# First group projected in ten pieces, and a new order of groups and tail steps in the last chunk

**Profiler page.** How to read it: one execution, slowest core, us unless ns; L and a number is a source line. 1 busy time by engine, 2 the same in 40 slices (tenths; PEclk the granted TensorE clock), 3 DMA queues, 4 the chain that set the end, 5 groups by cost and what they waited for, 6 DMA issues and landing times.

```text
span 679.0 us, 13277 instructions
## 1 busy us (share of the span) xinstructions
PE 603.9 (89%) x4576; PEld 480.6 (71%) x4576; DVE 507.1 (75%) x960; ACT 385.3 (57%) x965; POOL 347.1 (51%) x462
## 2 busy tenths in 40 slices
PE   5799899999998999999989999999697899996672
PEld 4678788878886888778766666877476677775461
DVE  4586778776877777757787777689587879998655
ACT  2256565665565556654655666465647566558731
POOL 1354445434443344325443334368678567898644
PEclk9799999999999999989999999999989989998875
DMA  6665564656343544445243442235523336442001
GB/s 186 153 158 155 142 152 113 187 152 150 90 115 91 134 109 100 109 131 126 64 108 80 113 108 63 64 93 122 145 63 94 94 99 148 116 119 78 31 26 37
DMA packets 72609, 75.00 MB, mean 110 GB/s; under 512 B 29272, under 2 KB 51547, under 8 KB 72543
## 3 DMA queue, kind: packets, MB, share of 16 engines
q1 hardware_dynamic: 72270, 73.51, 43.4%
q10 hardware_dynamic: 272, 0.66, 0.3%
HBM read 23.78 MB, written 7.61 MB: 46 GB/s over the span
## 4 chain that ended last, share of the span: by engine, by line
PE 57%; DVE 22%; issue 7%; ACT 5%; POOL 4%; DMA 3%; SPq 1%; POOLq 0%; DVEq 0%; ACTq 0%
PE pj L500 22%; PE s_ps L537 12%; DVE rope_p L707 8%; PE pt_ps L553 6%; PE misc L500 5%; PE pv_ps L568 4%; DVE neg_max L711 3%; ACT prob L1008 2%; DMA rope_s<-rope_p 2%; DVE fstats L732 2%; PE misc L606 2%; PE s_ps L545 1%; DVE o_turn L719 1%; DVE d_w L820 1%; POOL q_sb L1186 1%
## 5 line engine op out<-in xcount | busy, mean ns | idle before, releaser
L1186 POOL TENSOR_TENSOR q_sb<-rope_p,rope_s 128x512 f32<-128x512 f32 x124 | 160.5, 1295 | 193.6 <-DMA rope_s<-rope_p 133.8
L707 DVE TENSOR_TENSOR rope_p<-pj,rope_sb 128x1024 f32<-128x1024 f32 (+1 forms) x176 | 200.4, 1140 | 71.6 <-PE pj L500 69.8
L1008 ACT ACTIVATE prob<-s_ps,neg_max 128x128 f32<-128x128 f32 x512 | 146.8, 373 | 62.9 <-DVE neg_max L711 62.6
L500 PE MATMUL pj<-x_hi,w_hi 128*128 128x512 f32 (+1 forms) x352 | 151.0, 429 | 9.5 <-DVE x_lo L775 6.4
L1016 ACT COPY prob_t<-pt_ps 128x512 f32<-128x512 f32 x128 | 75.2, 587 | 129.1 <-PE pt_ps L553 128.2
L537 PE MATMUL s_ps<-k_sb,q_sb 128*128 128x128 f32 x992 | 137.0, 282 | 5.1 <-POOL q_sb L1186 5.0
L500 PE MATMUL pj<-x_lo,w_hi 128*128 128x512 f32 (+1 forms) x352 | 135.9, 386 | 0.0
L500 PE MATMUL pj<-x_hi,w_lo 128*128 128x512 f32 (+1 forms) x352 | 135.3, 384 | 0.0
L537 PEld LDWEIGHTS s_ps<-k_sb,q_sb 128*128 128x128 f32 x992 | 125.2, 194 | 14.0 <-issue 9.6
L711 DVE TENSOR_REDUCE neg_max<-s_ps 128x4 f32<-128x512 f32 x128 | 87.1, 680 | 14.7 <-PE s_ps L545 12.5
L553 PE MATMUL pt_ps<-id_f,prob 128*128 128x128 f32 x512 | 79.5, 279 | 11.4 <-ACT prob L1008 11.3
(11 more groups left out here) (180 smaller groups left out, 844.7 us busy)
## 6 DMA issues: line engine op xcount, KB each, us to landing
rope_s<-rope_p SPq DMA_DIRECT2D x288, 128.0 KB, 2.3
v_sb<-v_dram SPq DMA_DIRECT2D x32, 136.0 KB, 2.9
y<-x_steps SPq DMA_DIRECT2D x16, 256.0 KB, 3.1
out<-d_w SPq DMA_DIRECT2D x15, 256.0 KB, 2.6
x_in<-xt_steps SPq DMA_DIRECT2D x8, 320.0 KB, 3.4
rope_s<-rope_p SPq DMA_DIRECT2D x32, 80.0 KB, 2.1
x_in<-xt_steps SPq DMA_DIRECT2D x8, 288.0 KB, 3.3
rope_s<-rope_p SPq DMA_DIRECT2D x32, 72.0 KB, 2.3
```

Source lines behind the costliest of these rows:

```text
L500: last = mm(o, w(a, k), x(b, k), start=(k == 0 and n == 0), stop=(k == KT - 1 and n == 2))
L707: v.tensor_tensor(rope_p[:, job % RB, :, 0:n], bank[:, None, 0:n].broadcast_to([P, 2, n]), rope_sb[:, :, lo:hi], ALU.mult).then_inc(rope_m ...
L1008: last = sc.activation(prob[:, quad % 2, u, :], s_ps[quad % 2][:, u * KEYS:(u + 1) * KEYS], ACT.Exp, bias=neg_max[:, quad % 4, u:u + 1], s ...
L1186: gp.tensor_tensor(dst, c, s, ALU.add).then_inc(rope_add, 1)
```

**Starting point.**

| what | value |
|---|---|
| median of 3 runs | 676.71 us (676.29 to 676.99) |
| profiled execution, its own time | 680.83 us |
| its span | 679.0 us |
| PE busy | 603.9 us (89%) |
| VectorE (DVE) busy | 507.1 us (75%) |
| ScalarE (ACT) busy | 385.3 us (57%) |
| GpSimd (POOL) busy | 347.1 us (51%) |
| mean granted TensorE clock | 0.961 |

**Computes.**

```python
def _L0_attn_ref(x, wq, wk, wv, wo):      # x: (4, 1024, 256)
    q = apply_rope((x @ wq).reshape(B, S, 16, 128), cos, sin)
    k = apply_rope((x @ wk).reshape(B, S, 4, 128), cos, sin)
    v = (x @ wv).reshape(B, S, 4, 16)
    ...
    scores = einsum('bhqd,bhkd->bhqk', q, k) / sqrt(128) + mask
    return einsum('bhqk,bhkd->bhqd', softmax(scores), v) @ wo

def _L0_ffn_ref(x, ...):
    x_norm = layer_norm(x, in_gamma, in_beta)
    thought = x_norm[:, -1, :] @ agg_w + agg_b
    for _ in range(4):
        t = gelu(layer_norm(thought, pn_gamma, pn_beta) @ d1_w + d1_b)
        thought = thought + (t @ d2_w + d2_b)
    broadcast = (thought @ bc_w + bc_b)[:, None, :]
    gate = sigmoid(x @ gate_w + gate_b)
    return layer_norm(x + gate * broadcast, out_gamma, out_beta)

x = layernorm(x + _L0_attn_ref(x, ...))
x = layernorm(x + _L0_ffn_ref(x, ...))
```

**Modification.** The columns at which a projection of keys is cut move from 288 to 352. The first group is projected in ten pieces: keys and 256 columns of each head, then the rest of each; four PSUM banks are used in turn, and each piece has one swap DMA issued by SyncE and one by ScalarE. The rotation table, the weights and the value weights are loaded in another order and in parts, and the second group's weights are requested and split later. The scores of the first quad wait for five pieces. In the last chunk the first two quads of groups 1, 2 and 3 come first, then the second two of group 1, then those of groups 2 and 3 in turn; the last group's keys get a place of their own in `x_in`. The epilogue's steps of the first two token tiles stand earlier, as do the final stages FX0, FA0 and FB0 of the last chunk. The matmuls that put the tokens and the gate's bias into PSUM are taken out of `product` and issued before it. In other chunks the token splits XT0 and XT1 stand at other places.

```diff
-KSPLIT = EXT + 192
+KSPLIT = EXT + 256
...
+PIECES = [("K", 0, KSPLIT)] + [(n, EXT, KSPLIT) for n in range(REP)] + [("E", KSPLIT, XW)] + [(n, KSPLIT, XW) for n in range(REP)]
...
-    return stage * len(PJOBS) - max(stage - BARE, 0)
+    return stage * len(PJOBS) - max(stage - BARE, 0) + len(PIECES) - len(PJOBS)
...
-                NCH * GROUPS - 3: {(0, "A"): (1, 2), (0, "B"): (1, 3), (1, "A"): (2, "K"), (1, "B"): (2, 0), (2, "A"): (2, 1), (2, "B"): (2, 2), (3, "A"): (2, 3)},
+                NCH * GROUPS - 3: {(0, "A"): (1, 2), (0, "B"): (1, 3), (1, "A"): (2, "K"), (1, "B"): (2, 0), (2, "A"): (2, 1), (2, "B"): (2, 2), (2, "C"): (2, 3)},
...
-WHERE = [(quad // 4, quad % 4) for quad in range(NCH * 16 - 8)]
-WHERE += [(stage, m) for stage in (NCH * GROUPS - 2, NCH * GROUPS - 1) for m in (0, 1)]
+WHERE = [(quad // 4, quad % 4) for quad in range(NCH * 16 - 12)]
+WHERE += [(stage, m) for stage in range(NCH * GROUPS - 3, NCH * GROUPS) for m in (0, 1)]
+WHERE += [(NCH * GROUPS - 3, m) for m in (2, 3)]
 WHERE += [(stage, m) for m in (2, 3) for stage in (NCH * GROUPS - 2, NCH * GROUPS - 1)]
...
-PREPARE = {(8, "A"): ["XT0"], (8, "C"): ["XT1"], (10, "C"): ["V0"], (11, "C"): ["V1"]}
+PREPARE = {(7, "A"): ["XT0"], (9, "A"): ["XT1"], (10, "C"): ["V0"], (11, "C"): ["V1"]}
...
-OWN_LAST = {(12, "B"): ["OT0"], (13, "A"): ["OP0"], (13, "B"): ["BN0"], (14, "A"): ["NM0"], (14, "B"): ["X1T0", "ET"], (14, "C"): ["EP"], (15, "A"): ["G0", "EB"]}
+OWN_LAST = {(10, "B"): ["OT0"], (11, "A"): ["OP0"], (11, "B"): ["BN0"], (12, "A"): ["NM0"], (12, "C"): ["X1T0"], (13, "B"): ["G0"],
+            (14, "B"): ["ET"], (15, "A"): ["EP"], (15, "C"): ["EB"]}
...
-              "E7": {(15, "C"): "FX0"}}
+              "E7": {(14, "A"): "FX0", (14, "B"): "FA0", (15, "B"): "FB0"}}
...
+        k_last, k_last_front = x_in[:, 0, 0:LINE], x_in[:, 1, 0:FRONT]
...
+        first_banks = pj + pt_ps
+
+        def piece_at(n):
+
+            what, lo, hi = PIECES[n]
+            slot, at = (0, 0) if what in ("K", "E") else (1 + what // 2, what % 2 * (KSPLIT - EXT))
+            return slot, slice(at, at + hi - lo)
...
-        turn_banks, y_banks, x1_banks, z_banks = (pj[0], s_ps[0]), (pj[1], s_ps[1]), (pj[0], pt_ps[1]), (pt_ps[0], pj[1])
+        turn_banks, y_banks, x1_banks, z_banks = (pj[0], s_ps[0]), (pj[1], s_ps[1]), (pj[0], pt_ps[1]), (misc, pt_ps[0])
+
+        def keys_of(stage):
+            return (k_last_front, k_last) if stage == NCH * GROUPS - 1 else (k_front[:, stage % 2, :], k_line[:, stage % 2, :])
...
             load_x(0, 0)
             sp.dma_start(stage_w[:, :, 0:P], w_all[:, :, 0:P]).then_inc(wk_loaded, 16)
+            sp.dma_start(rope_sb[:, :, 0:KSPLIT], rope[0, :, :, 0:KSPLIT]).then_inc(first_rope, 16)
+            load_w(0)
             load_x(0, 1)
-            load_w(0)
-            sp.dma_start(rope_sb[:], rope[0]).then_inc(rope_loaded, 16)
+            sp.dma_start(rope_sb[:, :, KSPLIT:XW], rope[0, :, :, KSPLIT:XW]).then_inc(rope_loaded, 16)
...
-            for what in PJOBS:
-                swap(0, what)
+            for n in range(len(PIECES)):
+                slot, at = piece_at(n)
+                sp.wait_ge(rope_mul, n + 1)
+                sp.dma_start(rope_s[P // 2:P, slot, at], rope_p[0:P // 2, slot, 1, at]).then_inc(first_swap[n], 16)
...
+            def project_piece(n):
+                what, lo, hi = PIECES[n]
+                if what == "K":
+                    pe.wait_ge(wk_split, 1)
+                    pe.wait_ge(x_split, 1)
+                elif lo == EXT:
+                    pe.wait_ge(w_split[0], what // 2 + 1)
+                else:
+                    pe.wait_ge(x_split, 2)
+                if n >= len(first_banks):
+                    pe.wait_ge(rope_mul, n + 1 - len(first_banks))
+                col = 0 if what in ("K", "E") else (1 + what) * P
+                split_mm(first_banks[n % len(first_banks)][:, 0:hi - lo], lambda a, k: a[:, k, col:col + P],
+                         lambda b, k: b[:, 0, k, lo:hi]).then_inc(proj_done, 1)
...
-                if m == 0:
+                if quad == 0:
+                    pe.wait_ge(rope_add, 1 + REP)
+                elif quad == 2:
+                    pe.wait_ge(rope_add, len(PIECES))
+                elif m == 0:
                     pe.wait_ge(rope_add, first_job(stage + 1))
...
+            def tokens(t, bank):
+
+                if t == 2:
+                    pe.wait_ge(res_loaded, NCH * 32)
+                mm(bank[:, 0:D], id_f[:], y[:, t, :], start=True, stop=False)
+
+            def gate_bias(t, bank):
+                if t == 2:
+                    pe.wait_ge(misc_read, INDEX["G0", NCH - 1] + 1)
+                mm(bank[:, 0:D], v_lin[0:1, 0, DV:VW].broadcast_to([1, P]), v128[0:1, 0, :], start=True, stop=False)
+
...
-
...
-                if w == 0:
...
-                        pe.wait_ge(res_loaded, NCH * 32)
-                    mm(o, id_f[:], y[:, t, :], start=True, stop=False)
-                else:
-                    mm(o, v_lin[0:1, 0, DV:VW].broadcast_to([1, P]), v128[0:1, 0, :], start=True, stop=False)
                 pe.wait_ge(e_low, {(0, 2): 1, (1, 2): 2, (0, 3): 3, (1, 3): 4}[w, t])
                 for k in range(KT):
...
-            for what in PJOBS:
-                project(0, what)
+            for n in range(len(PIECES)):
+                project_piece(n)
...
+                                tokens(2, y_banks[0])
...
+            gate_bias(2, z_banks[0])
             transposes(NCH * 16 - 1)
+            tokens(3, y_banks[1])
+            gate_bias(3, z_banks[1])
             values(NCH * 16 - 1)
             pe.wait_ge(e_x1, 1)
...
+            def rotate_piece(n):
+                what, lo, hi = PIECES[n]
+                slot, at = piece_at(n)
+                dve.wait_ge(proj_done, n + 1)
+                if what == "K":
+                    dve.wait_ge(first_rope, 16)
+                elif lo == KSPLIT:
+                    dve.wait_ge(rope_loaded, 16)
+                    dve.wait_ge(rope_add, n - REP)
+                bank = first_banks[n % len(first_banks)][:, None, 0:hi - lo]
+                v.tensor_tensor(rope_p[:, slot, :, at], bank.broadcast_to([P, 2, hi - lo]), rope_sb[:, :, lo:hi], ALU.mult).then_inc(rope_mul, 1)
...
             def gate_sum(t):
+                dve.wait_ge(e_x1, t - 1)
                 link(v.tensor_tensor(f1[:, t, :], f1[:, t, :], x1[:, t, :], ALU.add))
-                known(1, t, f1[:, t, :])
...
             low_keys()
-            for name, arg, idx in STEP["first"][:2]:
-                step(name, arg, idx)
-            low_part(0)
-            for what in PJOBS:
-                rotate(0, what)
-                if what == 0:
-                    low_values()
+            step("XT0", 0, 0)
+            low_heads(0)
+            rotate_piece(0)
+            low_heads(1)
+            for n in range(1, 1 + REP):
+                rotate_piece(n)
+            step("XT1", 0, 0)
+            rotate_piece(1 + REP)
+            low_values()
+            for n in range(2 + REP, len(PIECES)):
+                rotate_piece(n)
             for (name, arg, idx), bank in zip(STEP["first"][2:], (misc, s_ps[1])):
                 step(name, arg, idx, bank)
-            low_part(1)
...
                     row_max(quad)
+                    if quad == 0:
+                        low_part(1)
...
             norm(0, 2, x1, y_banks[0][:, 0:D]).then_inc(e_x1, 1)
             normalize(NCH * 8 - 1)
             low(2, x1, 2, x1_banks[0])
-            final("FA0", *E7)
             low(3, o_sb, 3, turn_banks[1])
+            final("FG0", *E7)
             gated(2)
+            gate_sum(2)
             dve.wait_ge(e_done, 3)
             known(0, 3, y_banks[1][:, 0:D])
-            final("FB0", *E7)
-            dve.wait_ge(e_x1, 1)
-            gate_sum(2)
+            known(1, 2, f1[:, 2, :])
             norm(0, 3, x1, y_banks[1][:, 0:D]).then_inc(e_x1, 1)
             scaled(2)
             low(4, x1, 3, x1_banks[1])
             summed(2)
-            final("FG0", *E7)
+            final("FD0", *E7)
             gated(3)
-            dve.wait_ge(e_x1, 2)
             gate_sum(3)
+            known(1, 3, f1[:, 3, :])
             norm(2, 2, y, f2[:, 2, :]).then_inc(e_out, 1)
             scaled(3)
             summed(3)
-            final("FD0", *E7)
             norm(2, 3, y, f2[:, 3, :]).then_inc(e_out, 1)
...
             high_keys()
-            for name, arg, idx in STEP["first"][:2]:
-                step(name, arg, idx)
-            high_part(0)
+            step("XT0", 0, 0)
+            high_heads(0)
+            high_heads(1)
+            step("XT1", 0, 0)
+            for n in range(1 + REP):
+                swap_piece(n)
             act.dma_start(stage_w[:, :, WSTART[1]:WEND[1]], w_all[:, :, WSTART[1]:WEND[1]]).then_inc(w_loaded[1], 16)
+            high_values()
             spread_keys(0)
+            for n in range(1 + REP, len(PIECES)):
+                swap_piece(n)
```

(127 more changed lines are left out.)

17 lines of the change are left out of this document (7 added, 10 removed).

**Outcome.** New time over old: 1.0039, so close to no change.

| | before | changed |
|---|---|---|
| median | 676.26 us (20 runs) | 678.83 us (20 runs) |
| ratio | 1 | 1.0039, 95% interval 1.0023 to 1.0054 |
| profiled execution: its time, its span | 680.83, 679.0 us | 682.1, 680.3 us |
| mean granted clock | 0.961 | 0.960 |

The account below looks back on a forecast made before the run. TensorE was taken as the limit over most of the span, waiting at the two ends; 4 + 2.5 + 2.5 = 9 us gave 667.7 us, taken as 668.5 us for possibly late weights. The range was 663.5 to 674 us.

Parts of the forecast that it names:

- 4 us won at the start: Start: 2.5 us from the second group's projection starting earlier, plus 1.5 us from less low clock.
- 2.5 us in the last chunk: From 630 to 656 us: out projection, norm and gate of the first two token tiles begin two quads earlier, spread; 2.5 us.
- 2.5 us in the tail: Behind the last quad: token matmul, gate bias and one VectorE statistics step leave the chain or tail; 2.5 us.
- the one on the weights: Start: second group's weights issued later, split only behind the first maxima; next projection near 25.5 us, 2.5 us earlier than 28.09.
- The first steps at the start: Start: scores need only keys and half of each head, so first scores at about 22 us; next projection near 25.5 us.
- read off the chain of waits: Behind the last quad: the tokens' matmul, 0.85 us for two tiles, and the gate bias, 1.15 us, leave the chain.
- The strongest way to the other side: Last chunk's pulled-forward work stalls TensorE in order, and late second-group weights hold the start: 679 us; chance of slower 0.05.

**Why the prediction was wrong.**

The prediction was 668.5 us, made of 4 us won at the start, 2.5 us in the last chunk and 2.5 us in the tail. Measured were 678.83 us, 2.6 us slower than the kernel before.

**The main cause is the start, which was forecast as 4 us faster and is 5.2 us slower.** With only the start changed, the kernel took 681.64 us, ratio 1.0077 (1.0055 to 1.0099). The step that failed is the one on the weights: the prediction has the second group's weights issued and split later and lets the next projection hang on them alone. The third group's weights are late too, and they are what ends a longer wait. Their load stands in SyncE's queue behind all swaps of the first group and the store and reload of the values. In the changed kernel it was issued at 30.28 us and landed at 38.0; before it was issued at 27.70 and landed at 33.4. ScalarE has the split of these weights in its program ahead of the copy of the first quad's transposed probabilities; it stood for 9.5 us (before 2.4), TensorE for 4.3 us behind it, and the clock was 0.71 from 40 to 50 us. With that load moved ahead of the values' store and reload, and nothing else, the kernel took 675.26 us, about 4 us less, and the waits and the low clock of this stretch were gone. GpSimd and VectorE had waited in the same stretch, for a swap issued behind that load; what each of these waits costs by itself isn't shown.

**The first steps at the start came out as forecast, and were worth nothing.** The first scores had been expected at 22 us and the next projection at 25.5. The changed kernel's profile had them at 24.4 and 27.75, with the clock at half from 18.4 to 21.8 us, in the middle of the pieces, and again from 28.6 to 32.1; the clock of the stretch from 28 to 32 us was 0.58 where it had been 0.51. The same start code without these two low stretches had them at 22.3 and 25.9 us (the start alone) and at 22.5 and 26.2 us (the load moved). So their sizes were about right, and it was chance that the changed kernel's profile missed them. A pause of 1.4 us between the first and the second halves, where TensorE waits for the low part of the second token block on VectorE, was in the start alone and with the load moved. But with the load moved quad 16 comes at 95.8 us, and at 94.8 to 98.7 us in five profiles with the old start, and the whole kernel is only 1.4 us faster than before (ratio 0.9979, 0.9958 to 1.0001), of which the moved token splits alone, told below, would explain all. What takes up the earlier start even then is not shown.

**The end: the gain in the tail was right, and was given back before it.** Fronting the matmuls of tokens and gate bias by itself made the kernel 2.8 us faster (ratio 0.9958, 0.9936 to 0.9980) and its profile's tail 1.8 us shorter, where 2 us had been read off the chain of waits. That reading was not quite right: the 0.85 us are the tokens' two matmuls of one tile, the last, not of two tiles, and the bias of the other tile, 0.63 us, stood in the chain as well. With the whole end changed the stretch behind the last quad's maxima fell from 30.2 to 24.7 us, even more than forecast. But with the end alone the kernel took 677.55 us, ratio 0.9990 (0.9957 to 1.0023), since the nine quads before those maxima became 5.2 us longer. The term of 2.5 us for the epilogue begun two quads sooner failed: the idle time of TensorE there, 8.3 of 26 us, was taken for room, and its owner was not asked for. The largest new wait is one of 3.8 us at the last group's first scores. It ends with GpSimd's last sum for that group, and GpSimd was busy for 18.9 of the 20 us before. Projecting three of that group's heads sooner left the wait (4.9 us) and the time (ratio 1.0012, 0.9983 to 1.0041) as they were. That GpSimd's load is the cause is argued from this; no run gave GpSimd less to do.

The strongest way to the other side had named both late weights (the second group's) and stalls in the last chunk, and 679 us, but with a chance of 5 in 100.

**What the prediction left out won time.** The token splits of the other chunks were not counted. Moved by themselves they made the kernel 2.9 us faster (ratio 0.9957, 0.9927 to 0.9987; the medians differ by only 1.0 us): the transposes had waited 3.4 us for exponentials between 98 and 315 us, and no longer do. Taken one by one, +5.2 for the start, -2.9 for the splits and -0.7 for the end give +1.6 us, at the lower end of the interval of the measured +2.6 us (1.6 to 3.7). The -0.7 is itself no measured difference.

**What to carry to other kernels.**

When a prologue is cut finer so that the first result comes sooner, list every load and every in-order step that stands behind it, two stages ahead: here the first maxima came 2.5 us sooner and the load of the third group landed 4.6 us later, and the second decided. When work is brought forward to fill an engine's idle time, ask who ends that idle time; here it was another engine that was already full, and projecting sooner didn't help; whether less work there would was not tried. A small move of two steps that shared one quad in an engine's program was worth 2.9 us here (0.9 to 4.9), more than the rebuilt start and the rebuilt end. And compare one profile with several of the same code before a stretch is read off it: the same start had its first scores at 22.3 us in one profile and at 24.4 in another.

**What the runs showed of the hardware.**

The third group's load of weights, 640 KB, issued by the same queue, took 4.8 to 5.9 us to land in the five profiles with the old start (5.7 in that of the kernel before), 7.7 and 7.8 us in the two with the new start, where it stands behind the four loads of the values as before, and 5.6 us when it was issued ahead of the values' store. What held it in the two is not shown. A swap of 88 KB issued behind it took 5.9 us in the median, against 2.7 us when the load had been moved.

The stretches of half clock moved with small shifts of the schedule, and with chance. In the first 50 us there were 6.8 us of them before the change, 13.7 us in the changed kernel, 6.8 us with the same start in the start alone, and none with the load moved; the five profiles with the old start had 3.4 to 6.8 us.
